# Moving the side work of two interleaved LSTMs to other gaps of their half steps

## The diff under test

Only the tables change, and the aggregate of the layer norm's statistics becomes an entry of its own. The routing operations, up to three of which stood in one half step with two of them in one gap, now stand one in each of gaps 0, 1 and 2. The spline steps, the inner sums, the relus, the input groups of both LSTMs on TensorE (`L0_X_AT`, `L1_X_AT`), the presetting of the bias and the turned copies move too.

```diff
-ROUTE_AT = [(1, 1), (1, 2), (1, 3), (2, 1), (2, 1), (2, 2), (3, 1), (3, 1), (3, 2), (4, 1), (4, 1), (4, 2), (5, 1), (5, 1),
-            (5, 2), (6, 1), (6, 2)]
-SPLINE_AT = [(8, 1), (8, 2), (8, 3), (9, 1), (9, 2), (10, 1), (10, 3)]
-INNER_AT = [(7, 1), (11, 1), (12, 1), (13, 1), (14, 1), (15, 1), (16, 1), (16, 2)]
-OUT_AT = (2, 3)
-
-L0_X_AT = [6, 9, 10, 11]
-L1_X_AT = [13, 14, 15, 17]
+ROUTE_AT = [(1, 1), (1, 2), (2, 0), (2, 1), (2, 2), (3, 0), (3, 1), (3, 2), (4, 0), (4, 1), (4, 2), (5, 0), (5, 1), (5, 2),
+            (6, 0), (6, 1), (7, 1)]
+SPLINE_AT = [(8, 2), (9, 0), (9, 1), (9, 2), (10, 1), (11, 1), (12, 1)]
+AGGREGATE_AT = (10, 2)
+INNER_AT = [(11, 2), (12, 2), (13, 1), (14, 1), (15, 1), (16, 1), (16, 2), (19, 1)]
+OUT_AT = (4, 3)
+
+L0_X_AT = [9, 10, 11, 12]
+L1_X_AT = [14, 15, 17, 18]
 TURN_H_AT = [3, 4]
-FFN1_END_AT, TURN_X_AT, FFN1_IN_AT = 2, 3, [4, 5]
-TURN_TILE_AT, GATHER_AT, TURN_X1_AT = 7, 8, 12
-
-TANHS_AT, GELU_AT, X_T_AT, S1_AT = (1, 0), (1, 1), (3, 0), (5, 0)
-H_TOK_AT, TILE_T_AT, SPLINE_ROW_AT, X1_T_AT = (4, 1), (7, 0), (8, 0), (12, 0)
-RELU_AT = [(6, 0), (10, 1), (11, 0), (12, 1), (13, 0), (14, 0), (15, 0), (16, 0)]
-
-BIAS0_AT, BIAS1_AT = [(2, 0), (4, 0)], [(9, 0), (10, 0)]
+FFN1_END_AT, TURN_X_AT, FFN1_IN_AT = 4, 3, [6, 7]
+TURN_TILE_AT, GATHER_AT, TURN_X1_AT = 7, 8, 13
+
+TANHS_AT, GELU_AT, X_T_AT, S1_AT = (1, 0), (1, 1), (4, 1), (7, 1)
+H_TOK_AT, TILE_T_AT, SPLINE_ROW_AT, X1_T_AT = (5, 1), (7, 0), (8, 0), (13, 0)
+RELU_AT = [(9, 0), (10, 0), (11, 0), (12, 0), (14, 0), (15, 0), (16, 0), (18, 0)]
+
+BIAS0_AT, BIAS1_AT = [(3, 0), (6, 0)], [(4, 0), (5, 0)]
 BANKS = [(0, 0), (0, 1), (1, 0), (1, 1)]
 
-CLUSTER_AT, RSTD_AT, X_BETA_AT = (4, 0), (9, 1), (13, 1)
+CLUSTER_AT, RSTD_AT, X_BETA_AT = (4, 0), (10, 1), (14, 1)
...
                 if n == 4:
                     dve.wait_ge(mag_step, c.count(4, 4))
                     nc.vector.bn_stats(stats[:, :], y2[:, :]).then_inc(norm_step, 1)
-                    dve.wait_ge(norm_step, c.count(3, 1))
-                    nc.vector.bn_aggr(mean_var[:, :], stats[:, :]).then_inc(norm_step, 1)
...
                     for n in steps_at(SPLINE_AT, half, which):
                         spline_step(c0, n)
+                    if (half, which) == AGGREGATE_AT:
+                        dve.wait_ge(norm_step, c0.count(3, 1))
+                        nc.vector.bn_aggr(mean_var[:, :], stats[:, :]).then_inc(norm_step, 1)
```

## The program it belongs to

```python
def step(carry, xw_t):                      # both LSTMs; xw_t = x @ Wx + b
    i, f, o, g = split(xw_t + prev_h @ Wh)
    next_c = sigmoid(f) * prev_c + sigmoid(i) * tanh(g)
    next_h = sigmoid(o) * tanh(next_c)
...
cluster_idx = argmax(calibrate(x @ cluster_sigs.T))          # layer 0, feed-forward
tile_idx = cluster_idx * 8 + argmax(calibrate(x @ sigs.T) of that cluster)
comp = tanh(gelu(x @ w1 + b1) @ w2 + b2)
hh = relu(comp @ spline_w1[tile_idx] + spline_b1[tile_idx])
y = x + (hh @ spline_w2[tile_idx] + spline_b2[tile_idx]) * directions[tile_idx] * scale
y = layernorm(y) * gamma + beta
...
h = relu((x @ Win + bin_)[..., None] * W1 + b1)              # layer 1, feed-forward
out = (einsum(h, W2) + b2) @ Wout + bout
```

## Where the time went without the edit

| | before |
|---|---|
| time, median of 3 (us) | 347.03 (347.01 to 347.15) |
| the profiled execution's own time / its span (us) | 347.06 / 345.3 |
| TensorE matmul busy | 293.5 us, 85% |
| VectorE busy | 273.4 us, 79% |
| ScalarE busy | 205.4 us, 59% |
| GpSimd busy | 88.4 us, 26% |
| chain that ended last, by engine | DVE 48%, PE 27%, ACT 10%, issue 7%, POOL 4% |
| granted TensorE clock of the span | 1.00 |

### One profiled run, no edit

The page is one execution under the profiler, slowest core; times in us unless marked ns, Lnnn a source line. Parts: engine busy times, 40 slices in busy tenths (PEclk is TensorE's granted clock), DMA queues, the critical chain, the costliest instruction groups (busy, mean ns, idle before and its releaser), DMA issues.

```text
span 345.3 us, 14758 instructions
## 1 busy us (share of the span) xinstructions
PE 293.5 (85%) x5739; PEld 256.1 (74%) x5739; DVE 273.4 (79%) x1677; ACT 205.4 (59%) x858; POOL 88.4 (26%) x352
## 2 busy tenths in 40 slices
PE   5453889999999999999999999999999998857451
PEld 4343678889898888888888888898988886735340
DVE  3478677788888898988888988888888989876353
ACT  3423344566666666676666666666666675645344
POOL 2031223322323223232323223222232222312110
DMA  3310000000000000000000000000000000000000
GB/s 88 89 18 11 2 10 2 9 5 9 5 18 2 18 4 18 3 20 3 4 19 2 17 5 17 4 19 2 18 5 20 9 5 9 2 11 0 9 2 16
DMA packets 8259, 4.58 MB, mean 13 GB/s; under 512 B 2977, under 2 KB 7676, under 8 KB 8188
## 3 DMA queue, kind: packets, MB, share of 16 engines
q1 hardware_dynamic: 8028, 3.36, 3.7%
q10 hardware_dynamic: 160, 0.27, 0.3%
HBM read 2.57 MB, written 1.05 MB: 10 GB/s over the span
## 4 chain that ended last, share of the span: by engine, by line
DVE 48%; PE 27%; ACT 10%; issue 7%; POOL 4%; SPq 2%; DMA 1%; ACTq 0%; DVEq 0%
PE pre L486 18%; PE pre L462 7%; DVE gates L932 7%; DVE mixed L925 7%; DVE h_high L938 6%; DVE inner L1029 4%; ACT cell_tanh L691 4%; ACT gates L687 4%; DVE h_now L943 3%; ACT relus L699 3%; POOL rstd L415 3%; DVE gate_v L971 2%; DVE ranks L980 2%; DVE x_tok L1065 2%; DVE rank_m L983 1%
## 5 line engine op out<-in xcount | busy, mean ns | idle before, releaser
L486 PEld LDWEIGHTS pre<-h_high,whb 128*128 128x128 bf16 x3048 | 118.8, 108 | 67.8 <-DVE h_high L938 59.8
L486 PE MATMUL pre<-h_high,whb 128*128 128x16 f16 x3048 | 127.5, 177 | 34.3 <-DVE h_high L938 31.3
L391 POOL TENSOR_TENSOR h_low<-h_now,h_high 128x16 f16<-128x16 f32 x256 | 58.6, 229 | 241.2 <-DVE h_now L943 241.2
L691 ACT ACTIVATE cell_tanh<-gates 128x16 f32<-128x16 f32 x256 | 55.2, 216 | 82.0 <-DVE gates L932 72.7
L462 PE MATMUL pre<-x_t,wx 128*128 128x128 f32 x256 | 96.6, 487 | 1.0 <-ACT wx L657 0.6
L486 PE MATMUL pre<-h_low,whb 128*128 128x16 f16 x2032 | 95.6, 176 | 0.0
L687 ACT ACTIVATE gates<-pre 128x64 f32<-128x64 f32 x256 | 56.2, 219 | 46.1 <-PE pre L486 36.0
L486 PEld LDWEIGHTS pre<-h_low,whb 128*128 128x128 bf16 x2032 | 75.9, 106 | 1.2
L925 DVE SCALAR_TENSOR_TENSOR mixed<-gates 128x48 f32<-128x48 f32 x256 | 53.0, 207 | 26.0 <-ACT gates L687 23.6
L462 PEld LDWEIGHTS pre<-x_t,wx 128*128 128x128 f32 x256 | 63.9, 313 | 1.4 <-issue 0.7
L699 ACT ACTIVATE relus<-s,kb,kw 128x128 f32<-128x128 f32 x128 | 60.9, 481 | 0.0
(11 more groups left out here) (158 smaller groups left out, 276.7 us busy)
## 6 DMA issues: line engine op xcount, KB each, us to landing
x_tok<-in_x SPq DMA_DIRECT2D x16, 64.0 KB
out_x<-o_tok SPq DMA_DIRECT2D x16, 64.0 KB
wh<-in_L_cond_Wh SPq DMA_DIRECT2D x2, 256.0 KB, 3.2
wx<-in_L_cond_Wx ACTq DMA_DIRECT2D x1, 256.0 KB, 3.8
wx<-in_L_cond_Wx SPq DMA_DIRECT2D x1, 256.0 KB, 4.2
beta<-in_L_ffn_norm_beta SPq DMA_DIRECT2D x1, 64.0 KB, 3.1
gamma<-in_L_ffn_norm_gamma SPq DMA_DIRECT2D x1, 64.0 KB, 3.8
table<-in_L_ffn_directions SPq DMA_DIRECT2D x2, 32.0 KB, 2.5
```

The lines of the kernel that those rows point to most:

```text
L391: nc.gpsimd.tensor_tensor(h_low[l][p][:, now], h_now[l][:, :], h_high[l][p][:, now], ALU.subtract).then_inc(part_ready[l][1], 1)
L486: mm = pe.matmul(pre[l][p][:, q, s], whb[l][:, wp, g * D:(g + 1) * D], h_part_of(l, was, part, before), start=False, stop=True, skip_group ...
L691: nc.scalar.activation(cell_tanh[l][:, :], gates[l][:, CELL], ACT.Tanh, scale=0.5).then_inc(tanh_ready[l], 1)
```

## Forecast, written ahead of the run

Half steps were taken as bounded by the recurrence (1.01 us) or, with input products, TensorE (1.15 us), the rest being movable holdups. -(0.26 + 0.30 + 0.15) + 0.40, about -0.3 us over 16 rounds: -5 us, 342 us, range 336.5 to 347.5.

## On the chip

Run time went down by 2.2%.

The kernel after takes 339.53 us (median of 4 runs, 339.49 to 339.62), the kernel before beside it 347.09 us: a ratio of 0.9782, 95% interval 0.9770 to 0.9794. The profiled execution of after has a span of 337.7 us, 7.6 us less, at the same granted TensorE clock (1.00). The kernel before was measured again beside each set of experiments: 346.88 us and 347.01 us.

The account below looks back on a forecast made before the run.

Parts of the forecast that it names:

- the 1.01 us of an empty half step: Half step without input products, from one mix to the next: bounded by the chain gates, mix, cell, tanh, h, matmuls.
- the wait of VectorE for rstd and the wide step behind it: Layer norm stretch: 0.26 us idle goes, the last normalisation step's 0.35 us ahead of the mix partly; about 0.3 us gained.
- The routing's term of 0.26 us for the first sum behind h: After h of half step 1: gate_v delays the next mix; placed behind that mix, most of about 0.26 us goes.
- 0.26 + 0.15 less 0.15 for the one-hot: Routing half steps, per round: gate_v's 0.26 us and smaller holdups' 0.15 us gained, 0.15 us lost to the wide one-hot.
- The costs of 0.40 us: Per round: shared gap and wide one-hot about 0.15 us each, layer 0's four unbroken input groups 0.1 us.
- The wide one-hot ahead of the cell: Routing operation on VectorE, now standing ahead of the cell: a cost of about 0.15 us a round.
- The four input groups in a row: Layer 0's input groups on TensorE, following each other without a break: a cost of 0.1 us a round.
- The selection and the inner sum that share a gap: Routing's selection in one gap with an inner sum: a cost of about 0.15 us a round.
- The relus: Between the tanhs: they should fit in the wait for VectorE; no cost counted.
- The strongest way to the other side: Operations ahead of the cell lengthen six half steps by 0.1 us; about 352 us. Slower by over 0.2%: 0.17.
- Its other half: In the case for about 352 us: the removed waits only turn into waits for TensorE.

## Review

### Why the prediction was right in its direction and too small

The time was forecast at 342 us and is 339.5: 7.6 us less instead of 5. The picture behind it, half steps bounded by the recurrence or by TensorE and everything above that a holdup that can be moved, held with one correction: the 1.01 us of an empty half step is half of one LSTM's step and no floor of a single half step. With one LSTM alone, in the last rounds of the kernel before, the mixes are 1.99 to 2.04 us apart, and a half step behind a late one can be shorter: 0.87 us between the mixes of half steps 11 and 12 in the kernel before, behind 1.46. Its terms did not all hold.

**The main cause is the stretch of the layer norm, half steps 8 to 12.** It was forecast at 0.30 us a round, for the wait of VectorE for rstd and the wide step behind it. Undoing this stretch alone in the new kernel brought 350.8 instead of 339.5 us: 11.3 us, 0.72 us a round. The wait and the wide step were sized well: moving only the last norm step of the old kernel past the next mix, with an inner sum making way, took 4.15 us off (346.88 to 342.73), 0.25 us a round. What the forecast left out is the rest of the stretch: statistics and aggregate one behind the other ahead of a mix, and that TensorE could hold another input group in half step 12 once h came in time. That half step went from 1.48 us without a group to 1.15 us with one.

**It pays only with room elsewhere.** With the norm stretch alone in the old kernel, half step 12 fell from 1.48 to 0.86 us, but half step 2 rose from 1.22 to 1.64 us, since an input group of layer 1 now met the last product of the feed-forward part there, and 1.25 us in all were left (345.63 against 346.88). The new kernel has that product two half steps later, and its half step 2 takes 1.15 us. That moving this product is what freed the gain is read from the two traces; it was not run by itself. Without the norm stretch the other moves bring nothing together: with them made and it alone left at its old places, the kernel is 3.9 us slower than the kernel before (350.80 against 346.88).

**The routing's term of 0.26 us for the first sum behind h failed as placed.** It was argued from VectorE being late for the mix of half step 2, whose gates were ready. That was true (though the rows cited give 0.30 us and not 0.26), and with the routing alone changed the mix came 0.22 us earlier, but TensorE works without a gap through half steps 1 and 2, and the next gates waited 0.43 us for it instead of 0.19. A holdup of VectorE in a stretch that TensorE bounds is slack. The routing alone was worth 2.15 us (344.73 against 346.88), all of it in half steps 3 to 7; the forecast's 0.26 + 0.15 less 0.15 for the one-hot had been 4.2 us.

**The costs of 0.40 us did not come where they were placed.** The wide one-hot ahead of the cell: 0.13 us in its half step where the routing alone was changed (1.02 to 1.15), as forecast, but in the full change it stays at 1.02. The four input groups in a row: 1.17, 1.15, 1.15 and 1.15 us, and the half step behind them 0.93, so that nothing is left of a debt. The selection and the inner sum that share a gap: the mixes of that half step and the next are 1.10 us apart, 1.12 before.

**A cost in half steps 3 to 7 was missed.** That inner sum is the last one before layer 1's last feed-forward product, which now stands in half step 4, and the chain that ended last runs through the two: the next mixes are 1.32 us apart instead of 1.01, with the routing alone 1.03. By the forecast's terms half steps 1 to 7 should have lost 0.11 us a round (0.26 + 0.15 less 0.30); they grew by 0.15. The cause is read from the trace, for no run moves this sum and product alone.

**The relus were forecast to cost nothing between the tanhs, and they do not;** that they had cost something behind them was missed. Two of them put back behind the second tanh took 2.05 us (341.58 against 339.53). The trace puts it down to the one of half step 10: it makes the gates of half step 11 late by about 0.2 us, this carries on to the last norm step, and TensorE, which turns its result in half step 13, takes 1.07 instead of 0.93 us there.

**A cost at the end was missed.** The last output step of layer 1's feed-forward part now ends later in its round. In the last rounds, with nothing beside it, it stands ahead of the next chunk's product. Timeline of after, all engines, behind the last recurrent step:

```profile
326.81 0.21 POOL L392 TENSOR_TENSOR h_low<-h_now,h_high 128x16 f16<-128x16 f32 x1 [1.77 <-DVE h_now L944]
326.86 0.35 DVE L1030 SCALAR_TENSOR_TENSOR inner<-relus,kw,inner 128x128 f32<-128x128 f32 x1
327.26 0.79 PE L572 MATMUL ps_d<-wout,inner 128*128 128x128 f32 x2 [1.79 <-DVE inner L1030]
...
328.55 0.50 PE L514 MATMUL ps_d<-h_high,win2b 128*128 128x128 f16 x3 [0.39 <-DVE o_tok L1079]
```

The product of the last chunk starts 1.74 us behind the start of the last h_low, at 328.55; in the trace of before it is 0.17 us:

```profile
335.95 0.21 POOL L391 TENSOR_TENSOR h_low<-h_now,h_high 128x16 f16<-128x16 f32 x1 [1.77 <-DVE h_now L943]
...
336.12 0.50 PE L513 MATMUL ps_d<-h_high,win2b 128*128 128x128 f16 x3 [0.61 <-DVE o_tok L1080]
```

That is 1.57 us, once, taken off the gain.

Added up, half steps 8 to 13 gave 0.75 us a round where the forecast had 0.20 (0.30 less 0.10 for the input groups), and half steps 1 to 7 took 0.15 where it had a gain of 0.11. The two errors have opposite signs, so that the forecast came out closer, 2.5 us high, than its terms were: in part that is luck.

**The strongest way to the other side did not come about.** It had operations ahead of the cell lengthen the recurrence. With narrow ones the cell starts 0.24 to 0.27 us behind the mix, 0.24 without them. Its other half, gains that turn into waits for TensorE, is what happened to the routing in half steps 1 and 2, but not to the norm in the full change. Its own sum was wrong as well: 0.1 us in six half steps are 0.6 us a round and not 0.3, about 357 us and not 352.

### What to carry to other kernels

Before a holdup of one engine is priced, look at the engine that it feeds in the same half step: if that one has no gap there, the gain is a wait one step on; only where it stands idle for this work can the gain count. When a step moves, follow everything that must follow it to the place where it lands, and see what it meets there: here one input group on top of one product gave back two thirds of a gain. A late operation may cost nothing where it stands and show some half steps on, as the relu did, so its price is read along the chain. And a move that is free in the steady rounds may be paid once at the end, where nothing else runs beside it.

### What the runs showed that was not expected

An independent VectorE operation between two dependent ones costs next to nothing while it is short. In the new kernel the cell starts 0.24 us behind the mix with nothing between them (median), 0.24 to 0.25 us with an operation of 0.15 to 0.21 us there, 0.27 us with one of 0.22 or 0.23 us, and 0.39 us with one of 0.34 us, the one-hot. The parts do not add: undone one at a time from the kernel after, norm stretch, routing and two relus cost 11.3, 3.3 and 2.05 us, 16.6 together, while the whole change brought 7.6.
